# Ten blank matmuls in place of fourteen, and four blocks loaded in pieces in place of two

### What is the reference?

```python
x = _layernorm(x + _L0_gnn_ref(t, x, adj, alpha, W, b))      # mixes a*adj with the identity, divides by row sums
x = _layernorm(x + _L1_gnn_ref(x, adj, W_self, W_neigh))     # adj @ h / clip(row sums, 1)
x = _layernorm(x + _L2_gnn_ref(x, v, adj, adj, ...))         # 3 rounds: v = mlp(adj @ u), u = mlp(adj @ v)
x = _layernorm(x + _L3_gnn_ref(x, adj, W_in, W_out))         # a message over adj and one over adj.T

# in _L0_gnn_ref
A_prime = a * A
A_prime = A_prime.at[arange(N), arange(N)].set(jnp.diagonal(A_prime) + (1.0 - a))
out_degree = A_prime.sum(axis=1)
inv_deg = jnp.where(out_degree == 0.0, 0.0, 1.0 / out_degree)
return jax.nn.relu(inv_deg[:, None] * A_prime @ x @ W.T + b)
```

### What was edited?

`BLANKS` goes from 14 to 10. The third and fourth block (v = 2 and 3) are put into `PIECES` with two tiles to a piece, so each is loaded as two transfers of 512 KB. Two other places use the length of `PIECES`: the count of loads for each buffer's semaphore, and the point at which `first_t` is issued.

```diff
-BLANKS = 14
+BLANKS = 10
...
-PIECES = {0: 1, 1: 2}
+PIECES = {0: 1, 1: 2, 2: 2, 3: 2}
 LOADED = {v: sum(RAW[u] == RAW[v] for u in SEQ[len(PIECES):i + 1]) for i, v in enumerate(SEQ)}
```

### What did one profiled run look like?

One profiled execution on the slowest core, in us unless ns is written; L12 is line 12 of the kernel. 1 busy time (PEld: TensorE's weight loads), 2 busy tenths in 40 slices (PEclk: granted clock), 3 DMA queues, 4 the chain that ended last, 5 costly groups with the idle time before them and its releaser, 6 DMA issues.

```text
span 1739.3 us, 19567 instructions
## 1 busy us (share of the span) xinstructions
PE 1729.6 (99%) x7800; PEld 1408.1 (81%) x7800; DVE 1172.0 (67%) x1221; ACT 993.7 (57%) x1271; POOL 0.2 (0%) x4
## 2 busy tenths in 40 slices
PE   9999999999999999999999999999999999999998
PEld 5487888888888888888888888888888888888887
DVE  6988787856555446555565547554497657899986
ACT  2466775344466467756564446554464446667775
POOL 0000000000000000000000000000000000000000
PEclk9999999999999999999999999999999999999999
DMA  9998986455655556455555546454656657999994
GB/s 389 421 379 344 369 318 258 154 194 193 227 221 194 180 197 262 161 197 216 198 182 208 218 170 266 170 216 171 232 207 218 227 207 293 372 362 350 383 381 177
DMA packets 66538, 438.40 MB, mean 252 GB/s; under 512 B 7056, under 2 KB 11280, under 8 KB 14224
## 3 DMA queue, kind: packets, MB, share of 16 engines
q1 hardware_dynamic: 62336, 434.93, 66.0%
q10 hardware_dynamic: 4112, 2.23, 0.4%
HBM read 435.03 MB, written 2.10 MB: 251 GB/s over the span
## 4 chain that ended last, share of the span: by engine, by line
PE 95%; DVE 2%; DMA 1%; ACT 1%; issue 0%; SPq 0%; DVEq 0%; ACTq 0%
PE ps_main L1212 18%; PE ps_main L1213 18%; PE ps_main L1214 18%; PE ps_part L1214 10%; PE ps_part L1212 10%; PE ps_part L1213 10%; PE ps_rows L1256 4%; PE ps_main L1246 3%; PE ps_h L1250 1%; PE ps_h L1251 1%; PE ps_h L1252 1%; DVE acc L946 1%; DMA first_t<-in_first 1%; PE ps_h L1214 0%; PE ps_h L1212 0%
## 5 line engine op out<-in xcount | busy, mean ns | idle before, releaser
L1202 DVE TENSOR_TENSOR pool<-land,pool 128x2048 fp32r<-128x2048 f32 x362 | 825.6, 2288 | 410.6 <-ACT pool L804 280.2
L804 ACT CAST pool<-land 128x2048 fp32r<-128x2048 f32 x298 | 568.1, 1912 | 346.7 <-PE ps_part L1214 196.1
L1212 PE MATMUL ps_main<-pool,x_hi 128*128 128x512 f32 x1412 | 556.0, 394 | 0.6 <-DVE pool L1202 0.5
L1214 PE MATMUL ps_main<-pool,x_lo 128*128 128x512 f32 x1412 | 549.7, 389 | 0.0
L1213 PE MATMUL ps_main<-pool,x_hi 128*128 128x512 f32 x1412 | 549.7, 389 | 0.0
L1212 PEld LDWEIGHTS ps_main<-pool,x_hi 128*128 128x128 f32 x1412 | 265.3, 188 | 55.8 <-issue 1.2
L1214 PEld LDWEIGHTS ps_main<-pool,x_lo 128*128 128x128 f32 x1412 | 265.0, 188 | 55.5
L1213 PEld LDWEIGHTS ps_main<-pool,x_hi 128*128 128x128 f32 x1412 | 265.2, 188 | 54.0 <-issue 1.0
L1212 PE MATMUL ps_part<-pool,x_hi 128*128 128x512 f32 x760 | 300.0, 395 | 0.0
L1214 PE MATMUL ps_part<-pool,x_lo 128*128 128x512 f32 x760 | 295.9, 389 | 0.0
L1213 PE MATMUL ps_part<-pool,x_hi 128*128 128x512 f32 x760 | 295.8, 389 | 0.0
(11 more groups left out here) (143 smaller groups left out, 927.9 us busy)
## 6 DMA issues: line engine op xcount, KB each, us to landing
land<-in_at SPq DMA_DIRECT2D x320, 1024.0 KB, 4.9
land<-in_a SPq DMA_DIRECT2D x64, 1024.0 KB, 6.9
land<-in_a_rows SPq DMA_DIRECT2D x24, 1024.0 KB, 8.4
x_res<-in_x SPq DMA_DIRECT2D x7, 256.0 KB, 11.0
out<-h ACTq DMA_DIRECT2D x7, 256.0 KB, 13.9
land<-in_pieces SPq DMA_DIRECT2D x4, 256.0 KB, 4.4
land<-in_pieces SPq DMA_DIRECT2D x2, 512.0 KB, 6.5
agg<-in_xt SPq DMA_DIRECT2D x4, 256.0 KB, 13.5
```

The costliest lines, as they stand in the source:

```text
L804: nc.scalar.copy(pool[:, HI[v], :], loaded(v)).then_inc(act_groups, 1)
L1202: nc.vector.tensor_tensor(pool[:, RAW[v], :], loaded(v), pool[:, HI[v], :].bitcast(F32), ALU.subtract).then_inc(lo_done, 1)
L1212: nc.tensor.matmul(bank[:, :], tile(hi, jt), block_hi, start=t.first and j == 0, stop=False)
L1214: return nc.tensor.matmul(bank[:, :], tile(lo, jt), block_hi, start=False, stop=t.final and j == GJ - 1)
```

### What were the times without the change?

| what | before |
|---|---|
| median of three runs | 1741.43 us (1741.33 to 1742.09) |
| profiled execution, own time | 1741.2 us |
| its span | 1739.3 us |
| TensorE matmul busy | 1729.6 us (99%) |
| VectorE busy | 1172.0 us (67%) |
| ScalarE busy | 993.7 us (57%) |
| bytes read from HBM | 435.03 MB, 251 GB/s over the span |
| share of the last chain on TensorE | 95% |

### What was expected?

TensorE, busy 99% of the span, was taken as the bound, with the load queue and VectorE binding at the head. VectorE's delay and the 0.3 us gave 1741.4 + 6.3 - 0.3 = 1747.4 us, range 1743.5 to 1750.0 us.

### Did it help?

Change in run time: +0.55%.

| what | before | after |
|---|---|---|
| median | 1741.47 us (1741.33 to 1742.09, 6 runs) | 1750.68 us (1749.23 to 1753.86, 6 runs) |
| profiled execution, own time | 1741.2 us | 1750.31 us |
| its span | 1739.3 us | 1748.2 us |
| mean granted clock of TensorE | 0.999 | 0.997 |

The ratio after to before is 1.0055, with an interval of 1.0045 to 1.0065: the kernel is 9.2 us slower.

What follows compares the result with a forecast made beforehand.

Steps and rivals of the forecast that it cites:

- a small table that moved with the length of a Python dict: At the head, `first_t` is issued two blocks and two chunks of x later, behind the block of v = 4.
- VectorE's delay: At the head, VectorE waits for `first_t`, now landing near 20.3 us, so it starts 6.3 us later.
- it reaches TensorE whole: First row's fold and `h`: VectorE cannot catch up and TensorE's order is fixed, so all 6.3 us reach TensorE.
- the table overtakes the queued blocks: Rival at the head: VectorE only 1 us later, time stays at 1741.5 us; chance 0.12 for within 0.2%.
- VectorE catches up: Rival: VectorE makes up its delay during TensorE's second-row blocks, time stays 1741.5 us; chance 0.12 for within 0.2%.
- the 0.3 us: At the head, gain repaid because the table no longer stands ahead of the fifth block; subtracted in the sum.
- The gain at the head: Fewer blanks and halves start TensorE's work sooner, but the fifth block, loaded whole, limits this to 0 to 0.3 us.
- Four blanks fewer: At TensorE's head, they take 4/14 of 5.58 us, about 1.6 us, off.

### Why was the prediction right in direction and too small in size?

- **Forecast and outcome.** It gave 1747.4 us in a range of 1743.5 to 1750.0 us, and slower as the likeliest side at 0.85. The time is 1750.68 us, slower as forecast, and 0.7 us above the range. The loss is 9.2 us where 6.0 us were forecast.
- **The main cause: a small table that moved with the length of a Python dict.** The table `first_t` is issued where `v == len(PIECES)`, and went from behind the third block to behind the fifth, so VectorE, which starts with it, ran late. The prediction said so, and it holds. With this one move made alone in the kernel before, at fourteen blanks and two blocks in pieces, the kernel took 1749.42 us, 7.9 us over the 1741.52 us of the kernel before beside it.
- **VectorE's delay: sized right.** It was forecast at 6.3 us and measured 6.25 us (VectorE starts at 20.23 in place of 13.98 us; the table took 12.2 us from issue to landing in place of 9.0 us, and was issued 3.0 us later). The Trainium skill, DMA: Bandwidth & Descriptors, section "Queues, rings and completion order", says that on each DMA engine descriptors are taken in the order of the ring; the trace agrees, as the table landed right with the fifth block, 0.34 us after TensorE could start on it at 19.89 us.
- **That it reaches TensorE whole: right.** The eight matmuls of TensorE that use VectorE's `h` of the first row start 6.26 us later. With the table moved half as far VectorE was 3.26 us late, and these matmuls also 3.26 us. VectorE has no idle time between its first block and the fold, and TensorE's order is fixed, so nothing is made up. The rivals, that the table overtakes the queued blocks or that VectorE catches up, did not come.
- **The step that failed: the 6.3 us that reach TensorE whole, taken as the whole cost.** The sum 1741.4 + 6.3 - 0.3 treated TensorE's new wait of 5 us as lost time only and had no term for the clock behind it; it put that at nothing without a reason. In the trace the granted clock falls to 0.50 near 39.8 us, in the idle time, and is back at 1.00 only at 50 us. The eight matmuls behind `h` take 2.04 us instead of 1.13 us, and by 72 us the delay has grown from 6.26 to 8.39 us. With blank matmuls of a zeroed tile in both of TensorE's waits, for `fold` and for `h`, and everything else as changed, the clock stayed at 1.00, the delay grew by only 0.03 us from these eight matmuls on to the same point, and the kernel took 1748.1 us in place of 1750.68 us. So this term is 2.1 us by the trace and 2.5 us by the times, each against the kernel before beside it. With it and without the 0.3 us the sum would be 1741.4 + 6.3 + 2.1 = 1749.8 us; the last 0.9 us are open (0.5 us in the profiled run). The Trainium skill, TensorE: Matmul & The Clock Gate, section "What's actually happening", ties this clock to how busy TensorE has been recently; the trace agrees, with 0.50 behind the idle time and 1.00 where blanks filled it.
- **The gain at the head: rightly near nothing, with a part mis-sized.** Four blanks fewer were priced at 1.6 us; real work began only 1.0 us earlier (5.47 against 6.46 us). The price was an average over all fourteen, and the ones left out are quicker than that: fourteen take 5.58 us and ten take 4.63 us. Of the 1.0 us, 0.4 us were lost by the fifth block, which is loaded whole and for which TensorE waits at 19.89 us, and the other 0.6 us went into the wait for `fold`. With the halves alone, fourteen blanks and the table in its old place, the time was 1741.72 us, ratio 1.0002 (0.9992 to 1.0012). There TensorE finished the first row's blocks 0.33 us earlier and waited 0.28 us longer for VectorE's `h`, which alone sets when the row goes on. The 0.3 us that the sum granted are not there.
- **What stays open.** The changed kernel with its table put back took 1744.35 us, not 1741.5 us. Its profiled run lost 0.46 us at the head, where the table landed that much later, 0.7 us in a wait for ScalarE near 288 us, and 1.7 us more in a wait for VectorE near 304 us. It has ten blanks and ran on another chip than the kernel with the halves alone, but these two do not make the loss where the table is late: the changed kernel with twenty blanks in its first wait has ten at the head as well, ran on the same chip, and waits 0.58 us there and not 2.06 us. The 1.3 us between the changed kernel and the late table alone are not clear of the noise: their ratios are 1.0055 (1.0045 to 1.0065) and 1.0046 (1.0031 to 1.0061).

### What carries over to other kernels?

When a constant or the length of a table is changed, look for every other place that reads it; here the harm comes through a line that reads the length and is not in the diff. Price a small transfer by what waits for it and by the bytes queued ahead of it: 128.5 KB behind two more blocks cost 7.9 us, because a full VectorE and a TensorE with a fixed order stood behind it, and the wait brought the lower clock with it. If a new wait makes TensorE idle for some microseconds, add a term for the clock behind it, read from stretches at either level, and when such a wait can't be removed, fill the next one too: blanks in the first wait alone left the time at 1750.35 us, and blanks in both gave 1748.1 us against 1750.68 us without any. Only the part of the low stretch in which TensorE is not waiting anyway has to be priced.

### What did the runs show of the hardware that was not expected?

- The clock did not need one long idle stretch to fall. With the table half as late it fell at 40.5 us, behind a single wait of 1.65 us and 0.8 us of matmuls of one column. With the first wait filled it fell at 44.1 us, behind a wait of 0.75 us, 1.05 us of such matmuls and 0.6 us of the next wait. But with the table late alone it fell only at 42.8 us, just behind a wait of 4.83 us. The wait of 0.82 us for `h`, with the halves alone, left it at 1.00.
- The cost does not follow the length of the waits or of the whole low stretch. It was 2.3 us behind 3.5 us of waits (the table half as late) and 2.1 us behind 6.3 us of them (the changed kernel), whose low stretches were 6.8 and 10.2 us long. It was half of the part of the low stretch that lay behind the start of the matmuls on VectorE's `h`: 4.7 us and 4.4 us of it. At 0.50 the work takes about twice its time (the eight matmuls 2.04 us in place of 1.13 us), and ahead of that point VectorE set the pace.
- The changed kernel with its table put back spread over 4.3 us in ten runs (1741.84 to 1746.15 us), the halves alone over 1.4 us, each at a mean granted clock of 0.998 or more.
